# A decoder layer's last stage, from the attention sums to the sending of tokens, regrouped into four groups of tiles

**Trace summary.** How to read it: one execution, slowest core, us unless ns; L and a number is a source line. 1 busy time by engine, 2 the same in 40 slices (tenths; PEclk the granted TensorE clock), 3 DMA queues, 4 the chain that set the end, 5 groups by cost and what they waited for, 6 DMA issues and landing times. The chain is left out here.

```text
span 1184.0 us, 32140 instructions
## 1 busy us (share of the span) xinstructions
PE 975.6 (82%) x11004; PEld 705.9 (60%) x11004; DVE 790.2 (67%) x1919; ACT 761.5 (64%) x1272; POOL 773.1 (65%) x686
## 2 busy tenths in 40 slices
PE   6975579999999999999999999999999985630580
PEld 4533247766677677676766767777677764530360
DVE  6553487778887877788878778887887650660024
ACT  5543247777878777777887777778777764220334
POOL 6532488878777888787878887878788650107250
PEclk9886589999999999999999999999999998855595
DMA  6102546666665666666666667766665663901214
GB/s 211 54 17 47 92 117 164 168 184 177 164 173 155 167 162 178 176 171 170 162 166 159 171 174 174 176 165 166 157 172 145 153 169 113 312 1 37 42 32 101
DMA packets 85960, 168.54 MB, mean 142 GB/s; under 512 B 25706, under 2 KB 49690, under 8 KB 85400
## 3 DMA queue, kind: packets, MB, share of 16 engines
q1 hardware_dynamic: 83672, 164.67, 54.1%
q0 software_dynamic: 1664, 2.31, 0.7%
q10 hardware_dynamic: 576, 0.92, 0.2%
HBM read 80.50 MB, written 13.95 MB: 80 GB/s over the span
## 5 line engine op out<-in xcount | busy, mean ns | idle before, releaser
L1112 DVE TENSOR_REDUCE b_mx<-psum 128x1 f32<-128x500 f32 x672 | 426.2, 669 | 153.6 <-PE psum L1014 153.1
L1072 ACT ACTIVATE b_prob<-psum 125x896 f32<-125x896 f32 x384 | 351.4, 916 | 130.8 <-PE psum L966 130.5
L1014 PE MATMUL psum<-b_khi,b_qmax 128*128 128x500 f32 x672 | 248.2, 424 | 21.0 <-DVE b_mx L1112 9.0
L966 PE MATMUL psum<-b_qstack,b_stack 123*125 123x224 f32 x1536 | 258.7, 291 | 6.5 <-DMA b_qstack<-bias_nodes 4.3
L966 PEld LDWEIGHTS psum<-b_qstack,b_stack 123*125 123x125 f32 x1536 | 201.4, 188 | 49.1 <-issue 36.5
L1179 POOL TENSOR_TENSOR b_kt<-b_kt,tab 128x500 f32<-128x500 f32 x96 | 120.6, 1257 | 128.0 <-DVE b_kt L1120 128.0
L949 PEld LDWEIGHTS psum<-b_prob,cross_vx 125*32 125x32 f32 x6144 | 140.5, 109 | 88.5 <-issue 80.8
L949 PE MATMUL psum<-b_prob,cross_vx 125*32 125x112 f32 x6144 | 187.7, 262 | 1.5 <-ACT b_o L1055 0.9
L200 ACT ACTIVATE xin<-xin,ctx_shift,ctx_rstd 125x128 f32<-125x128 f32 x384 | 172.5, 486 | 1.1 <-POOL ctx_shift L192 1.1
L1172 POOL TENSOR_TENSOR b_qstack<-b_qs,ct 96x896 fp32r<-96x896 f32 x96 | 159.9, 1679 | 0.0
L1014 PEld LDWEIGHTS psum<-b_khi,b_qmax 128*128 128x128 f32 x672 | 113.0, 194 | 59.2 <-DVE b_mx L1112 54.0
(11 more groups left out here) (190 smaller groups left out, 993.6 us busy)
## 6 DMA issues: line engine op xcount, KB each, us to landing
b_stack<-b_khi SPq DMA_DIRECT2D x256, 187.5 KB, 3.0
b_qstack<-bias_nodes SPq DMA_DIRECT2D x384, 91.0 KB
xin<-ctx_in SPq DMA_DIRECT2D x96, 256.0 KB, 2.8
b_stack<-b_klo SPq DMA_DIRECT2D x128, 187.5 KB, 3.4
c_w<-w SPq DMA_DIRECT2D x2, 2048.0 KB, 11.8
o_sums<-b_o SPq DMA_DIRECT2D x16, 224.0 KB, 3.0
c_o<-o_sums SPq DMA_DIRECT2D x4, 896.0 KB, 7.8
b_qs<-xq_split SPq DMA_DIRECT2D x96, 28.0 KB, 2.0
```

The lines of the kernel that those rows point to most:

```text
L966: mm = pe.matmul(psum[0:CH, 2 * (c % 2) + g // 2, GC * (g % 2):GC * (g % 2 + 1)], stack[0:97 + 2 * HAT, n % 2, g, c * CH:(c + 1) * CH], qs ...
L1014: pe.matmul(psum[:, BK + (seq(0, n) * NU + j) % 2, 0:KB], qmax[:, n % 2, :, :].rearrange("p h q -> p (h q)")[:, 128 * m:128 * (m + 1)], kh ...
L1072: act.activation(prob[:, c % 4, :].rearrange("p (a c) -> p a c", a=2), psum[0:CH, 2 * (c % 2):2 * (c % 2) + 2, 0:HALF], ACT.Exp).then_inc( ...
L1112: dve.tensor_reduce(mx[:, m, r:r + 1], psum[:, BK + (seq(0, n) * NU + j) % 2, 0:KB], AX.X, ALU.max)\
```

**Old kernel.**

| what | us |
|---|---|
| median of 3 runs | 1191.69 (1190.35 to 1194.56) |
| the profiled execution, its own time | 1185.87 |
| its span, first to last instruction | 1184.0 |
| before the third stage's sums arrive | 1005 |
| from there to the first send | 60 |
| the 32 sends | 39 |
| after the sends, to the end | 80 |

**Computes.**

```python
attended = attended.transpose(0, 2, 1, 3).reshape(B, L_q, D_MODEL)
attended = attended @ Wout.T + b_out
gate = jax.nn.sigmoid(attended @ Wgate.T + b_gate)
output = gate * attended + (1.0 - gate) * residual
...
x = _layernorm(x + output)
...
logits = xf.astype(jnp.float32) @ w_router + b_router
gates = jax.nn.softmax(logits, axis=-1)
topv, topi = jax.lax.top_k(gates, TOP_K)
cap = max(1, int(CAP_FACTOR * n / e))
e_flat = topi.reshape(-1)
onehot = jax.nn.one_hot(e_flat, e, dtype=jnp.int32)
pos = jnp.cumsum(onehot, axis=0)[jnp.arange(n * TOP_K), e_flat] - 1
keep = pos < cap
buf = jnp.zeros((e, cap, d), x.dtype).at[e_flat, posc].add(jnp.where(keep[:, None], xf[tok], 0.0))
```

**Change tried.** Each step is done for four groups of four tiles. The engines' orders interleave the groups. The biases of the two products are added on TensorE by a product with a row of ones. The gate is 1/(1+exp(-x)): the exponential on ScalarE, the rest on VectorE. The deviation's inverse is taken on GpSimd with a power, and ScalarE normalises. The counts of earlier tiles run along in `cum`, and a product with ones adds them to the places of a group. GpSimd sends a group's tokens when its rows are there. The tokens to send lie in a tile that the experts' input uses later, not in the one of the sums.

```diff
         @block.gpsimd
...
+            def deviations(g):
+                tiles = slice(GT * g, GT * (g + 1))
+                pool.wait_ge(var_made, GT * (g + 1))
+                own.link(pool.tensor_tensor(work[:, 0, :], mv[:, tiles, 1], known[:, 0, :], ALU.add))
+                own.link(pool.tensor_tensor(rstd[:, 1, tiles], work[:, 0, :], known[:, 1, :], ALU.pow))
+                own.link(pool.tensor_tensor(work[:, 1, :], mv[:, tiles, 0], known[:, 2, :], ALU.mult))
+                pool.tensor_tensor(shift[:, tiles], work[:, 1, :], rstd[:, 1, tiles], ALU.mult).then_inc(dev_made, 1)
+
+            def send(g, tiles):
+                pool.wait_ge(rows_made, g + 1)
+                pool.wait_ge(xs_made, TOPK * (g + 1) + 1)
...
+            less_residual(0)
+            deviations(0)
+            less_residual(1)
+            deviations(1)
+            send(0, (0, 1))
+            less_residual(2)
+            send(0, (2, 3))
+            deviations(2)
+            send(1, (4, 5))
+            less_residual(3)
+            send(1, (6, 7))
+            deviations(3)
+            send(2, range(8, 12))
+            send(3, range(12, 16))
...
         @block.tensor
...
+            def product(g, weights, bias):
+                for i in range(GT):
+                    t = GT * g + i
+                    pe.matmul(psum[0:TP, 4, i * D:(i + 1) * D], cT[:, t * TP:(t + 1) * TP], weights,
+                              start=True, stop=False)
+                    mm = pe.matmul(psum[0:TP, 4, i * D:(i + 1) * D], C("ones")[0:1, 0:TP], bias[0:1],
+                                   start=False, stop=True)
+                return mm
...
+            turn_gate(1)
+            turn_tokens(0)
+            gate(1)
+            logits(0)
+            turn_attended(2)
+            attended(2)
+            places(0)
+            turn_sums(3, range(12, 16))
+            turn_gate(2)
+            turn_tokens(1)
+            gate(2)
+            logits(1)
...
         @block.scalar
...
-            act.activation(x2[:], x2[:], ACT.Sigmoid).then_inc(sig_out, 1)
...
+            def opposite_exponential(g):
+
+                act.wait_ge(g_made, g + 1)
+                act.activation(four(x2, g), bank4(4), ACT.Exp, scale=-1.0).then_inc(sig_out, 1)
...
         @block.vector
...
+            def mix(g):
+                e, u = four(x2, g), four(gated, g)
+                dve.wait_ge(sig_out, g + 1)
+                own.link(dve.tensor_scalar(e, e, 1.0, None, ALU.add))
+                own.link(dve.reciprocal(e, e))
+                dve.wait_ge(less_made, g + 1)
+                own.link(dve.tensor_tensor(u, u, e, ALU.mult))
+                dve.scalar_tensor_tensor(out=u, in0=four(x1, g), scalar=2.0, in1=u, op0=ALU.mult, op1=ALU.add)\
+                   .then_inc(res_made, 1)
+                dve.wait_ge(res_made, g + 1)
+                for t in range(GT * g, GT * (g + 1)):
+                    own.mark(dve.bn_stats(stats[:, t, :], gated[:, t, :]))
+                own.settle()
+                for t in range(GT * g, GT * (g + 1)):
+                    dve.bn_aggr(mv[:, t, :], stats[:, t, :]).then_inc(var_made, 1)
+
+            def choose(g):
+                tiles = slice(GT * g, GT * (g + 1))
+                spread = lambda n: strided(col[:, n, tiles], [[1, GT], [0, E]])
+                dve.wait_ge(l_made, g + 1)
...
+            def place(g):
+                tiles = slice(GT * g, GT * (g + 1))
+                dve.wait_ge(p_made, g + 1)
...
+            divide(0)
+            divide(1)
+            mix(0)
+            divide(2)
+            choose(0)
+            mix(1)
+            place(0)
+            divide(3)
+            choose(1)
+            mix(2)
+            place(1)
+            choose(2)
+            mix(3)
+            place(2)
+            choose(3)
+            place(3)
```

More of the change, by code:

```diff
@@ L1223, in mix_and_experts @@
     SEG = N // 4
+    GT = NT // NGRP
     with ExitStack() as ctx:
@@ L1236, in mix_and_experts @@
         rt = k.sb("c_rt", [TP, 8, NT, E])
+        cum = k.sb("c_cum", [TP, NT + 1, E])
+        known = k.sb("c_known", [TP, 3, GT])
+        work = k.sb("c_work", [TP, 2, GT])
+        shift = k.sb("c_shift", [TP, NT])
         col = k.sb("c_col", [TP, 2, NT])
@@ L1250, in mix_and_experts @@
         xb = k.sb("c_xb", [TP, NQ, D + 1])
-        xbT = k.sb("c_xbT", [128, SLOTS])
-        obT = k.sb("c_obT", [128, SLOTS])
+        late = k.sb("c_late", [128, 2 * SLOTS])
+        xbT, obT = late[:, 0:SLOTS], late[:, SLOTS:2 * SLOTS]
         picked = o[0:TP].rearrange("p b c t -> p (b c t)")[:, 0:TOPK * NT * D]\
                         .rearrange("p (n t d) -> p n t d", n=TOPK, t=NT)
-        xs = o[0:TP].rearrange("p b c t -> p (b c t)")[:, 0:TOPK * NT * (D + 1)]\
-                    .rearrange("p (n t d) -> p n t d", n=TOPK, t=NT)
+        xs = late[0:TP, 0:TOPK * NT * (D + 1)].rearrange("p (n t d) -> p n t d", n=TOPK, t=NT)
         y = att
@@ L1262, in mix_and_experts @@
         own_v = k.sem("c_own_v")
-        oT_made, att_out, aT_made, aT_out, w_made, a_out, cT_made, cT_out, g_made, g_out, sig_out = (
+        oT_made, att_out, aT_made, aT_out, w_made, a_out, cT_made, cT_out, g_made, sig_out = (
             k.sem("c_oT_made"), k.sem("c_att_out"), k.sem("c_aT_made"), k.sem("c_aT_out"), k.sem("c_w_made"),
-            k.sem("c_a_out"), k.sem("c_cT_made"), k.sem("c_cT_out"), k.sem("c_g_made"), k.sem("c_g_out"),
+            k.sem("c_a_out"), k.sem("c_cT_made"), k.sem("c_cT_out"), k.sem("c_g_made"),
             k.sem("c_sig_out"))
[L1267 to L1271, removed]
+        std_in, std_out, res_made, var_made, dev_made, x2_made, x2T_made, x2T_out = (
+            k.sem("c_std_in"), k.sem("c_std_out"), k.sem("c_res_made"), k.sem("c_var_made"), k.sem("c_dev_made"),
+            k.sem("c_x2_made"), k.sem("c_x2T_made"), k.sem("c_x2T_out"))
+        l_made, e_in, e_out, sel_made, p_made, rows_made = (
+            k.sem("c_l_made"), k.sem("c_e_in"), k.sem("c_e_out"), k.sem("c_sel"), k.sem("c_p_made"), k.sem("c_rows"))
+        own_p, emptied = k.sem("c_own_p"), k.sem("c_emptied")
         cleared, zeroed, sent = k.sem("c_cleared"), k.sem("c_zeroed"), k.sem("c_sent")
@@ L1281, in mix_and_experts @@
         fin, stored = k.sem("c_fin"), k.sem("c_stored")
-        weights_made, second_weighted = k.sem("c_weights_made"), k.sem("c_second_weighted")
+        second_weighted = k.sem("c_second_weighted")
         block = ctx.enter_context(nc.Block())
@@ L1291, in _ @@
             sp.wait_ge(cleared, 1)
-            sp.dma_start(queue_rows, xb[:]).then_inc(zeroed, 16)
+            sp.dma_start(queue_rows, xb[:]).then_inc(emptied, 16)
             for n in range(TOPK):
@@ L1311, in _ @@
                 sp.dma_start(out_rows[:, 4 * n:4 * n + 4, :], gated[:, 4 * n:4 * n + 4, :]).then_inc(stored, 16)
-            sp.wait_ge(zeroed, 16 * (1 + TOPK))
+            sp.wait_ge(zeroed, 16 * TOPK)
             sp.wait_ge(stored, 64)
@@ L1316, in _ @@
         def _(pool):
[L1318 to L1329, removed]
+            own = Own(pool, own_p)
@@ new lines, in _, with less_residual @@
+            for m, value in enumerate((EPS_LN, -0.5, -1.0)):
+                own.mark(pool.memset(known[:, m, :], value))
+            own.settle()
+            def less_residual(g):
+                tiles = slice(GT * g, GT * (g + 1))
+                pool.wait_ge(cT_made, g + 1)
+                pool.tensor_tensor(gated[:, tiles, :], gated[:, tiles, :], x1[:, tiles, :], ALU.subtract)\
+                    .then_inc(less_made, 1)
+            def deviations(g):
[5 more added lines that the diff above has]
+                pool.tensor_tensor(shift[:, tiles], work[:, 1, :], rstd[:, 1, tiles], ALU.mult).then_inc(dev_made, 1)
@@ new lines, in send @@
+            def send(g, tiles):
+                pool.wait_ge(rows_made, g + 1)
+                pool.wait_ge(xs_made, TOPK * (g + 1) + 1)
+                if g == 0:
+                    pool.wait_ge(emptied, 16)
+                for t in tiles:
+                    for n in range(TOPK):
+                        pool.indirect_dma_start(
+                            out=queue, out_offset=bass.IndirectOffsetOnAxis(ap=row[:, n, t:t + 1], axis=0),
+                            in_=xs[:, n, t, :], in_offset=None, bounds_check=SLOTS - 1, oob_is_err=False)\
+                            .then_inc(sent, 16)
@@ L1331, in _ @@
+            less_residual(0)
[12 more added lines that the diff above has]
+            send(3, range(12, 16))
+            pool.wait_ge(zeroed, 16 * TOPK)
             for n in range(NQ // 2):
@@ L1338, in _ @@
                         .then_inc(placed, 16)
[L1340 to L1356, removed]
@@ L1358, in _ @@
         @block.tensor
         def _(pe):
[L1361 to L1392, removed]
+            def turn_sums(g, tiles):
+                pe.wait_ge(got_o[g], 16)
+                for t in tiles:
+                    if t >= 2:
+                        pe.wait_ge(att_out, t - 1)
```

(238 more changed lines are left out.)

13 lines of the change are left out of this document (1 added, 12 removed).

**Estimate beforehand.** One serial chain ending in 32 GpSimd sends was taken to bound the stage; four rounds of 19.5 us, places and eight sends end at 1110.7 against 1103.3, 7 us later, tail unchanged: 1198 us, range 1185 to 1208.

**Outcome.** Change in run time: +2.9%.

The changed kernel took 1227.78 us (median of 4 runs, 1225.13 to 1230.59) against 1193.12 us before: a ratio of 1.0293, 95% interval 1.0259 to 1.0326, 34.7 us slower. The direction was forecast, the size was not: the time lies outside the range of 1185 to 1208.

What follows compares the result with a forecast made beforehand.

Steps and rivals of the forecast that it cites:

- Sends under other work: GpSimd's sends: 24 of 32 run under other work, only the last eight (9.7 us) follow their row numbers; 29 us off the chain.
- the tail behind them: The work after the last send: claimed to be unchanged.
- The reciprocal: VectorE, where ScalarE's sigmoid stood: 6.3 ns per element, about 3.4 us over 512 elements, 13.4 us for four groups.
- The round: VectorE's order chains the groups, mix to choice through GpSimd's power, normalising, turning and logits: 19.5 us a round.
- mix: VectorE's part of a round with the reciprocal: 6.5 us.
- turning, copying, logits: Middle of a round: turning 0.84 and logits 1.32 with the copy and the next gate product between them, 4 us.
- choice: Part of a round, before the next group's mix in VectorE's order: 4.2 us.
- the deviations: Part of a round after the mix: 2.5 us, of which GpSimd's power is 1.02.
- normalising: Part of a round after the deviations: 1.4 us.
- the first mix: Start of the four rounds: the first exponential should be ready near 1020 us.
- the last choice, places and sends: After four rounds end at 1098: last places 3 us, eight sends 9.7; sends end at 1110.7. Choice 4.2 a round.
- The way to a faster time: Hand-offs and a round's middle overlap better: round 16 us, sends end at 1097, time 1185 us; chance of faster 0.24.

**Why the prediction had the direction right and the size wrong.**

**The main cause.** The change adds the biases of two products on TensorE, by a product of one row of ones after each product of 128 rows. Each change between one row and 128 rows left the weight loads idle for 0.25 us at the lower clock, and a group's product of four tiles took 5.3 to 5.7 us at that clock (3.0 us at the full one); the kernel before took 3.50 us for sixteen tiles, at the full clock. On the chain of waits the products grew from 7.0 to 41.4 us. With bias products over 128 rows, the same in number, 20.9 us of the 34.7 came back; without any, 25.4 us. Put alone into the kernel before, without any groups, one-row bias products cost 34.3 us and 128-row ones 6.7 us. There the clock was part of the price: the two products grew from 7.0 to 39.7 us, and with the 0.80 us a tile measured before the clock fell they would have taken 25.6 us, so by this estimate some 14 us went with the fall of the clock.

**Sends under other work: right, but small beside the rest.** The prediction let 24 of 32 sends run early and left eight, 9.7 us, behind the last row numbers. So it was: the last eight took from 1138.4 to 1147.6 us, and the tail behind them kept its length (80.8 us before, 81.1 after). With the bias products and the reciprocals both out, the grouped kernel was 0.5% faster than the kernel before (ratio 0.9954, 4.9 us), so the regrouping gives some 5 us net, not the 29 us of the sends: its rounds take most of that back. Those 5 us flatter the regrouping, for that kernel leaves out the biases and the gate's inverse altogether, which the kernel before still computes.

**The reciprocal: right.** It was priced at 3.4 us a group by a smaller one in the trace, 13.4 in all, on the chain. It measured 3.35 us, and leaving the four out gave 14.9 us. The 6.3 ns an element named for it are not what the row of 1654 ns for 240 elements gives, which is 6.9; they are the step to it from a row of 652 ns for 80 elements in the same trace, and the 3.4 us follow from that step. Measured, an element costs 6.5 ns, against 1.35 ns in a VectorE multiplication of the same 512 elements (692 ns). The Trainium skill ("VectorE: DVE Perf Modes", section "First, the fixed hardware budget") says that the reciprocal is an iterative division with a repeat count of 8; the trace agrees that its elements cost more, by a factor of nearly 5, and shows nothing of the count.

**The round: the step that failed.** A round runs from the end of one group's mix (the gate and the layer norm's sums on VectorE) to the end of the next group's. The prediction summed it to 19.5 us, with 4 us for turning, copying, logits "and the next gate product between them", as if that product kept the pace of the kernel before. In the last round, which holds only this one product, these 4 us took 7.9: turning 1.0, the product 5.3, the logits 1.6. The other terms came out near their sizes (measured, then summed): mix 6.5 and 6.5, choice 4.2 and 4.2, the deviations 2.0 and 2.5, normalising 1.7 and 1.4. And a second product was not in the sum at all: the exponential that the choice of experts needs stands in ScalarE's order behind a copy of another group's product with Wout, so the round before that one held two such products, the second of 5.7 us. The three rounds measured 31.1, 32.5 and 22.4 us, 86.0 where 58.5 had been summed, and these 27.5 us are nearly all that the forecast missed. Without bias products the three were 23.5, 25.1 and 18.9, 67.5 in all, so the missing second product and the waits in order, some 9 us, are a smaller error beside the main one. The direction held for what was priced: without bias products the kernel took 1202.4 us, 9.9 above the kernel before, where 1198 was forecast. Luck had a part in that, for those 9 us were half made up by terms summed too long: the first mix ended 2.7 us earlier after the first transposes than was summed, and the last choice, places and sends took some 2.3 us less.

**What the diff showed and was not costed.** The prediction has no term for the two lines of the bias product, neither for twice the records nor for what they do to the others. The two products of the kernel before had 128 rows throughout, and their records could not show what a change to one row costs.

**The size, in sum.** Of 34.7 us, bias products 25.4 and reciprocals 14.9 were lost, and the rest of the change gave back 5.6 (4.9 against the kernel before as it ran beside). They were taken out in this order; how much each would give alone, with the other still in, was not tried for the reciprocal.

**The way to a faster time** was named as rounds of 16 us. Nothing of it came: even without bias products no round was below 18.9 us. Only with the reciprocals left out as well did the last one take 15.5 us.

**What to carry to other kernels.**

A bias added on TensorE with one row of ones is not a small product: count its records and its weight loads in full, and look for idle time of the load path where the number of rows changes between neighbours. If the bias must be added there, a product of the same number of rows, or one product for many tiles, costs less; both were faster here. And when steps are cut into groups, sum a whole round in the engines' written orders, with every instruction that an in-order engine has ahead of the one wanted.

**What the runs showed of the hardware that was not expected.**

A weight load of one row takes as long as one of 128 rows: 257 and 262 ns in the median of the changed kernel. The Trainium skill ("TensorE: Matmul & The Clock Gate", section "LDWEIGHTS (loading the stationary operand)") says that the columns and not the rows set a load's time; the trace agrees.

Where all products had 128 rows, loads ran under the products: in the kernel before both were busy 3.60 of 3.60 us. Between one row and 128 rows they did not, with 0.25 us idle each time at the lower clock, and a pair of records took 0.70 us there against 0.43 with 128 rows throughout; at the full clock it was 0.40 against 0.22. The same page of the Trainium skill (section "The mechanism") lists that a load overlaps a product in flight only where the row group differs; ahead of that list the section also lets a load into the background weight buffer go ahead of products in flight. These runs don't agree with the list as it is worded: loads of 128 rows overlapped products of the same 128 rows, and at the change of rows they did not. Why the change of rows does this no run here shows.

The granted clock fell to its lower level (1.2 of 2.4 GHz) within an unbroken run of one-row and 128-row products, in the kernel before with one-row bias products put in: from 1.00 in the stretch from 1020 to 1030 us to 0.50 from 1040 on, with TensorE shown as busy for 10.00 of 10.00 us in the stretch between them, where it was 0.55. With 128-row bias products in the same place it stayed at 1.00. So TensorE shown busy throughout does not by itself mean that the full clock is kept. What the chip goes by, these runs don't show.
